# Making a group's sources inside the last accumulation of the group before

## The edit

The sources of the next group are issued from inside `accumulate` of the odd `svs` chunk, after the three matmuls of its second side, and ahead of that side's riding matmul and of what `after` lists behind the chunk. The increment of `taken` (the product's buffer is free) moves to the last of those three matmuls explicitly. `SS_SIZES` is (2, 2, 2, 2), so `early` is false at each of the three places. The first group of a tile has its sources where they were.

```diff
-        def accumulate(t, at, u, p):
+        def accumulate(t, at, u, p, next_sources=None, early=False):
...
                         ins = add(2 + c, sum_w[:, k, :], p[:, C3 * side + c, :], side == 0, side == 1)
+                        if next_sources and side == 1 and c == C3 - 1:
+                            ins.then_inc(taken, 1)
+                    if next_sources and side == 1 and not early:
+                        next_sources()
                     if (at_chunk[at], side) in rides:
                         ride(t, u, (at_chunk[at], side))
+                    if next_sources and side == 0 and early:
+                        next_sources()
...
-                if n in vv_first[1:]:
-                    sources(t, u, vv_first.index(n), last)
...
                     pe.wait_ge(made, t * NCH + n + 1)
-                    ins = accumulate(t, at, u, P[p_before[n] % NP])
-                    ins.then_inc(taken, 1)
+                    p = P[p_before[n] % NP]
+                    if n in odd_at[:-1]:
+                        i = odd_at.index(n) + 1
+                        accumulate(t, at, u, p, lambda: sources(t, u, i, last), not SS_SIZES[i])
+                    else:
+                        accumulate(t, at, u, p).then_inc(taken, 1)
```

## The computation

```python
a0, a1 = agg[:, :64], agg[:, 64:].reshape(n, 32, 3)
xs, xv = node_features[:, :64], node_features[:, 64:].reshape(n, 32, 3)
u0 = jnp.einsum('nu,nv,uvw->nw', xs, a0, Wu_ss) * INV64 \
   + jnp.einsum('nui,nvi,uvw->nw', xv, a1, Wu_vv) * (INV_SQRT3 * INV32)
u1 = jnp.einsum('nu,nvi,uvw->nwi', xs, a1, Wu_sv) * INV_SQRT2048 \
   + jnp.einsum('nui,nv,uvw->nwi', xv, a0, Wu_vs) * INV_SQRT2048
u0 = u0 + xs @ Lu_s * INV8
u1 = u1 + jnp.einsum('nui,uw->nwi', xv, Lu_v) * INV_SQRT32
return node_features + concatenate([u0, u1.reshape(n, 96)])
```

## Where the time went without the edit

| | |
|---|---|
| time, median of 3 runs | 6041.4 us (6037.54 to 6043.1) |
| the profiled execution, its span | 6036.96 us, 6035.0 us |
| TensorE busy | 5622.8 us (93%) |
| VectorE busy | 5546.0 us (92%) |
| GpSimd busy | 5547.1 us (92%) |
| ScalarE busy | 2639.6 us (44%) |

### Its profile

One profiled execution on the slowest core, in us unless ns is written; L12 is line 12 of the kernel. 1 busy time (PEld: TensorE's weight loads), 2 busy tenths in 40 slices (PEclk: granted clock), 3 DMA queues, 4 the chain that ended last, 5 costly groups with the idle time before them and its releaser, 6 DMA issues.

```text
span 6035.0 us, 125184 instructions
## 1 busy us (share of the span) xinstructions
PE 5622.8 (93%) x41800; PEld 2892.2 (48%) x41800; DVE 5546.0 (92%) x8328; ACT 2639.6 (44%) x4401; POOL 5547.1 (92%) x2729
## 2 busy tenths in 40 slices
PE   4999999999779999999999999999999999999998
PEld 4998898888723333333333333333333333333333
DVE  4877787878679999999999999999999999999998
ACT  3655555555433434343434344444434343434343
POOL 4888888888779999999999999999999999999998
PEclk7999999999989999999999999999999999999999
DMA  8666666666578787878787878787778777777775
GB/s 284 138 122 121 123 125 119 124 124 121 95 165 174 158 173 158 173 158 173 159 172 161 171 161 171 160 171 161 170 161 170 163 170 163 168 165 167 165 166 108
DMA packets 512855, 943.14 MB, mean 156 GB/s; under 512 B 234704, under 2 KB 397888, under 8 KB 494972
## 3 DMA queue, kind: packets, MB, share of 16 engines
q1 hardware_dynamic: 296300, 811.97, 59.5%
q0 software_dynamic: 216400, 129.70, 13.9%
HBM read 745.55 MB, written 226.52 MB: 161 GB/s over the span
## 4 chain that ended last, share of the span: by engine, by line
PE 32%; DVE 26%; issue 12%; ACT 1%; DMA 0%; DVEq 0%; POOL 0%; SPq 0%; ACTq 0%; POOLq 0%
DVE VP L1076 15%; PE U L1150 13%; DVE P L1076 11%; PE ring L1107 6%; PE U L1133 6%; PE U L1182 3%; PE U L1139 2%; ACT ring L998 1%; PE ring L1091 1%; PE ring L1093 1%; DMA v_more<-sum_vectors 0%; DVEq L1054 0%; DVEq L1067 0%; DMA A<-agg 0%; POOL G L922 0%
## 5 line engine op out<-in xcount | busy, mean ns | idle before, releaser
L922 POOL TENSOR_TENSOR G<-s_a,s_more 128x1000 f32<-128x1000 f32 x1200 | 2775.5, 2346 | 31.1 <-DMA s_more<-sum_scalars 31.1
L1076 DVE TENSOR_TENSOR P<-ring,v_ba 128x3000 f32<-128x3000 f32 x800 | 2586.6, 3276 | 18.3 <-PE ring L1107 17.3
L1133 PE MATMUL U<-P,sum_w 128*32 128x500 f32 x9600 | 1454.7, 584 | 122.6 <-DVE P L1076 122.6
L1182 PE MATMUL U<-VP,w_vv 128*32 128x500 f32 x3200 | 1445.9, 584 | 0.3 <-POOL VP L937 0.3
L1076 DVE TENSOR_TENSOR VP<-ring,v_ba 128x2000 f32<-128x2000 f32 (+1 forms) x800 | 1335.8, 1712 | 54.9 <-ACT ring L998 54.9
L1150 PE MATMUL U<-G,w_ss 128*32 128x500 f32 x9600 | 1249.8, 588 | 6.2
L998 ACT ACTIVATE ring<-v_more 128x1000 f32<-128x1000 f32 x600 | 477.8, 796 | 1306.7 <-DVE P L1076 1253.0
L359 POOL DMA_INDIRECT agg<-total,to_i x400 | 812.1, 2030 | 187.8 <-issue 129.3
L1133 PEld LDWEIGHTS U<-P,sum_w 128*32 128x32 f32 x9600 | 364.9, 109 | 927.1 <-issue 489.7
L1107 PE MATMUL ring<-s_a,w_u 64*128 64x500 f32 x1600 | 778.0, 606 | 33.5 <-DVE VP L1076 20.6
L643 PE MATMUL acc<-msg,same 125*125 125x164 f32 x3200 | 782.2, 398 | 1.0 <-ACT total L565 0.9
(11 more groups left out here) (80 smaller groups left out, 7432.3 us busy)
## 6 DMA issues: line engine op xcount, KB each, us to landing
v_more<-sum_vectors SPq DMA_DIRECT2D x400, 562.5 KB, 11.5
s_a<-h_scalars SPq DMA_DIRECT2D x100, 1000.0 KB, 10.9
v_ba<-h_vectors SPq DMA_DIRECT2D x200, 375.0 KB, 6.1
v_ba<-sum_vectors SPq DMA_DIRECT2D x400, 187.5 KB, 5.3
s_more<-sum_scalars SPq DMA_DIRECT2D x600, 125.0 KB, 6.9
sum_vectors<-st SPq DMA_DIRECT2D x600, 62.5 KB, 1.7
agg<-zeros POOLq DMA_DIRECT2D x25, 1262.5 KB, 36.7
xn<-x SPq DMA_DIRECT2D x100, 312.5 KB
```

The source lines that it names most:

```text
L922: nc.gpsimd.tensor_tensor(G[g % NB][:, :, :], s_a[u][:, j0:j0 + JG, :], s_more[:, k - 1, :].unsqueeze(1).broadcast_to((128, JG, T)), ALU.m ...
L1076: nc.vector.tensor_tensor(out, banks(n).unsqueeze(2).broadcast_to((128, end - first, repeats, T)), b, ALU.mult).then_inc(made, 1)
L1133: return nc.tensor.matmul(to, w, moving, start=(at == starts[g] and begin), stop=(at == stops[g] and end))
L1182: ins = nc.tensor.matmul(to, w[:, V * half:V * half + V], moving, start=(n == first_ride and not half), stop=(n == last_ride))
```

## Timing with the edit

About level: a run takes 0.19% less time than it did.

The changed kernel takes 6028.65 us (median of 15 runs, 6025.1 to 6032.26), the kernel before 6040.79 us beside it: a ratio of 0.9981, 95% interval 0.9973 to 0.9988. It is faster by 12.1 us, half of the 23 us that were forecast.

The account below looks back on a forecast made before the run. The prediction took VectorE to bound the node stage, with 25 us of waits for TensorE's sources to remove. The whole wait less a few microseconds given back made 6041 - 23 = 6018 us, range 6012 to 6036.

Parts of the forecast that it names:

- first step: Node stage: VectorE sets the pace, waiting only for TensorE's sources in one group of four, 0.26 us a tile, 25 us.
- The second step: Slow group: its sources, started ahead of the scalar set, come 1.0 us earlier, where 0.26 us would do.
- the price at the first boundary: Ahead of the linear term: the rider alone costs up to 0.84 us, but most of it should overlap that term.
- second best: If the rider doesn't overlap the linear term, some 0.1 us of the wait stays: a gain of 15 us.
- The likeliest case: The whole wait goes, less a few microseconds given back: 6041 - 23 = 6018 us; chance of faster 0.78.
- The step on the other two boundaries: At the second and third boundary the rider alone costs up to 0.84 us each, delaying TensorE, not VectorE.
- The way to a slower end: Lone rider between two layouts costs 1.5 us, not 0.84: sources 0.5 us later, 49 us more, 6090 us; slower 0.07.

## Looking back

### Why the forecast had the direction right and half the size

The forecast's first step was that VectorE sets the pace in the node stage and that all it waits for is TensorE's sources (the matmuls that fill the banks for the mixed products) in one group of four, 0.26 us a tile. That held. With the sources still moved ahead, but behind the rider (the vector matmul on the fourth 32 columns) and not ahead of it, that delay is gone and the kernel takes 6009.8 us, 30.1 us less than the 6039.9 us beside it (20 to 40 by the 95% interval); the forecast put the whole wait at 25 us, and 0.27 us in 100 tiles make 27. ScalarE's longer waits for loads, which grew from 53 to 258 us, didn't hold the rest of the gain: in the run with the linear term spread over 128 rows they still were 200 us, and no delay stayed.

The second step, that the sources of that group would start 1.0 us earlier, held at their own boundary and was lost on the way there. With only the first boundary, the one ahead of the linear term, put back as it was, they start 2.38 us behind the group's first vector product instead of 3.43, so 1.05 us earlier: 0.84 for passing the scalar set, as the run with the sources behind the rider shows (2.59 us), and 0.21 for passing the rider, which ran that much behind its neighbours. (The scalar set is the one of GpSimd's products `G` that stood ahead of those sources.) In the change as it is they start at 3.33 us, and the 0.95 us between the two is the rider at the first boundary.

The step that failed is the price at the first boundary. The forecast said that the rider there, once behind the sources, would mostly overlap with the linear term, because that term leaves the rider's columns free. Free columns weren't enough. The rider ran alone, two passes and a change of layout, 0.95 us in each tile, and that is the main cause of the measured outcome: it took back 0.95 of the 1.05 us, so that 16 of the 27 us of delay stayed. With the first boundary alone put back as it was, the kernel takes 6010.9 us, and with the first boundary alone changed it takes 6111.1 us, 71 us more than before the change. What the rider lacked was a neighbour of its own layout: it reads 128 rows, the linear term read 64. With the linear term spread over 128 rows by zero weights, both start within 0.01 us, and the kernel takes 6010.6 us. Nor was there anything to gain at that boundary: its sources start 2.28 us behind their group's first vector product before the change and after it, because they wait for that product and not for the rider. Of the three moved sets only the second was one that VectorE waited for.

The Trainium skill, TensorEngine Tiling (Array Packing), section Key Properties, says that a change of the tiling mode, and not just of the tile, drains TensorE. The traces agree: between passes of one layout it is 0.42 us from start to start, from the last sources to the rider 0.52 us, from the rider's second pass to the linear term about as much (0.95 - 0.42 = 0.53), and the linear term waited for both passes of the rider; the run with one layout for both took that wait away. That a drain inside the engine is the reason is the page's statement; the runs show only that the layout decides.

The forecast did name this case as its second best: if the rider doesn't overlap, 0.1 us of the wait stays and the gain is 15 us. It was 0.16 us and 12 us. The likeliest case, 6018 us, was the wrong one of the two; the range of 6012 to 6036 us held the 6028.65 us by the second case and not by the path that was called likeliest.

The step on the other two boundaries held in its outcome, no cost to VectorE: 6010.9 us with the sources ahead of the rider there and 6009.8 us with them behind it. But the price of up to 0.84 us on TensorE that the forecast set for each of them wasn't seen there as a rider alone: the scalar set that follows has the rider's layout, and starts beside it within 0.01 us. The way to a slower end, a lone rider of 1.5 us, didn't come: it cost 0.95 us. But its place was the right one, as the 71 us of the first boundary alone show.

### What to carry to other kernels

A small matmul that is free because it fills spare columns beside others is free only there. Before something is put ahead of it, look at what will then run beside it: here matmuls with the same row layout took it in, and those with another one left it to stand alone, at 0.95 us instead of none. If what follows has another layout, put the set that is to go earlier behind the last matmul that rides on the set before it; here that is worth 30 us where the place ahead of it was worth 12. Look also at which of the moved sets is late at all: the one that paid the price here started 2.28 us behind its product before and after. And measure a small wait by the distance between starts, not by the idle time: the table of waits showed 17.3 us where the delay was 27, and 0.7 us where it was 16.

### What the hardware showed that was not expected

The recorded starts of matmuls on different columns slip past each other. Behind the second sources of the change, TensorE's timeline has

```profile
3014.87 0.61 PE L1188 MATMUL U<-VP,w_vv 128*32 128x500 f32 x1
3014.88 0.62 PE L1150 MATMUL U<-G,w_ss 128*32 128x500 f32 x3
...
3016.58 0.59 PE L1150 MATMUL U<-VP,w_vv 128*32 128x500 f32 x3
3016.99 0.58 PE L1150 MATMUL U<-G,w_ss 128*32 128x500 f32 x1
```

The rider holds the fourth 32 columns for two passes; the other three go on with the scalar sets, and from then on the fourth columns lag by one matmul. At 3016.58 the next set (`VP`) starts in three columns, while the last pass of the scalar set before it (`G`), which stands ahead of it in the program, starts in the fourth only at 3016.99. The Trainium skill, TensorE: Matmul & The Clock Gate, section Step-by-step: what each phase is for, says that the matmuls themselves stay in program order; the recorded starts differ by 0.41 us the other way round between columns, and the measurement decides. This is why a rider costs nothing at once in front of a set of its own layout. In this tile it wasn't paid later either. At the next sources the rider of that boundary goes behind them in turn, and the last passes ahead of them start together again, at 3022.86 us in the fourth columns and 3022.87 in the others. Behind those sources the fourth columns lag once more, and have caught up by the last accumulation of the tile: it starts at 3031.44, just behind the VectorE product that it reads, which ends at 3024.93 + 6.46 = 3031.39 us, and its rider at 3031.46. What such a lag costs where neither happens, no run shows.
